# Second score pass without its mask matmuls, with GpSimd zeroing the entries above the diagonal

## The chip, the cores and the metric

One core of one Trainium2 chip runs the kernel. The metric is device time in microseconds; of several runs the median counts. The engines are called as the profile calls them: PE (TensorE's matmuls), PEld (its weight loads), DVE (VectorE), ACT (ScalarE), POOL (GpSimd) and SP (the queue that issues most DMAs). PSUM is the memory that matmuls write, in eight banks; SBUF is the memory the other operands lie in.

## What is computed

The input `x` has 2 sequences of 1024 rows of 256 numbers. It is normalised, and two branches read the result: causal attention with 16 heads of 16 numbers, and a mixture of 32 experts (each token uses 4, at most 128 tokens per expert) beside a shared expert. Cut to what matters:

```python
scores = jnp.einsum('bhqd,bhkd->bhqk', q, k) * SCALE + rel * alibi_slopes
causal_mask = pos[None, :] > pos[:, None]
scores = jnp.where(causal_mask[None, None], -jnp.inf, scores)
attn = jnp.maximum(jax.nn.softmax(scores, axis=-1), 1e-10)
attended = jnp.einsum('bhqk,bhkd->bhqd', attn, v)
s = attended @ out_w.T + out_b
x = x + s * silu(moe_and_shared_expert(xn))
```

The floor of 1e-10 also holds above the diagonal. The kernel adds it as 1e-10 times the sum of all values (the tile `UL`), and therefore needs, for each probability p, the number max(p - 1e-10, 0): zero above the diagonal.

## The kernel before, in words

After a prologue of about 118 us (transposes, projections, routing) the kernel goes through 32 units. Unit u is one head of one sequence in the attention branch, and expert u in the other branch. The work is written out as phases: `phase(it, k)` exists once for each engine, and each engine runs its phases k = -2 to 32 in program order, mostly in a loop that holds four of them. An engine that meets a wait holds up all that stands behind it in its own program. Three units are in work in phase k:

- Unit k+2 has its first score pass. PE's `pass1` computes the scores of one tile of 128 queries against all keys up to the diagonal, with the mask added by a matmul of the identity `IDB` with `MQ` (L730). DVE's `row_max` (L1263) takes the maximum, ACT's `exp1` (L1003) the sum of exponentials. A tile is one step s = 0 to 7.
- Unit k+1 has its softmax shift worked out on POOL in `chain` (L1452 to L1482): 13 small operations from the row sums `LSUM`, in the middle of which ACT takes one exponential, `exp_seed` (L1018, into `LEX`). The result is transposed by PE (`c_transpose`, step 5), copied by DVE and written by DMA into the query operand in `STACKS`, where the second pass of the next phase reads it.
- Unit k has its second score pass with keys as rows. In step s PE's `pass2` first writes the mask into the diagonal block of 128 columns (L756: identity times `MK`, with `MK` at -1e30 above the diagonal), and then adds the scores (L760). ACT's `exp2` (L1012) writes the probabilities into `PB` (two buffers, for even and odd units), DVE's `clamp` (L1269) subtracts 1e-10 and takes the maximum with zero. PE's `values` multiplies `PB` by the values: batch 0 (tiles of s = 0 to 6) in step 0 of the next phase, batch 1 (s = 7) in step 2 of it.

The other branch runs between these steps on the same engines: expert k+2 on PE in L807, L822 and L832, the shared expert in L853 and L861. In step 1 of a phase PE runs `expert_down` (L832) behind `values`; ACT then runs `weigh` (L1054), which reads what L832 wrote, and right behind it `exp_seed`. So the second half of POOL's `chain` waits, through ACT, for PE's step 1.

POOL's program for a phase is, in this order: `chain(k+1)`, `scatter` (L1555, an indirect DMA), `prepare_values` (L1508), `gather` (L1515 and L1519, an indirect DMA, up to expert 31), then in one phase of four `copy_scales` and `add_shared` (L1536, L1544), and in another of four `copy_block` (L1528, L1530). Its waits are written with `hold`, which waits for a semaphore and counts up a second one.

Of the kernel before, what the change touches and what calls it, by code (L numbers as in the profile page):

```python
# [18 lines left out]
BF16 = mybir.dt.bfloat16  # L19
# [6 lines left out]
P = 128  # L26
# [67 lines left out]
def value_order(batch):  # L94

    queues = {c: [(s, c) for s in VALUE_BATCH[batch] if step_tile(s) <= NQ - 1 - c] for c in range(4)}
    filled = {c: 0 for c in queues}
    order = []
    while any(queues.values()):
        c = min((c for c in queues if queues[c]), key=lambda c: (filled[c], -c))  # L100
        s, _ = queues[c].pop(0)
        filled[c] += 2 if c >= step_tile(s) else 1
        order.append((s, c))
    return order


def build(nc, x, in_proj, in_b, out_w, out_b, slopes, w_norm, w_router, w_gate, w_up, w_down,
          sw_gate, sw_up, sw_down, w_sg, out):
    ctx = ExitStack()
    with ctx:  # L110
        def sb(name, shape, dt=F32):
            return ctx.enter_context(nc.sbuf_tensor(name, shape, dt))

        def sem(name):
            return ctx.enter_context(nc.semaphore(name))
# [52 lines left out]
        IDF = sb("IDF", [P, P])  # L168
        IDB = sb("IDB", [P, P], BF16)
        MQ = sb("MQ", [P, P], BF16)  # L170
        MK = sb("MK", [P, P], BF16)
        LT = sb("LT", [P, P], BF16)
        ONEB = sb("ONEB", [P, P], BF16)
        SL = sb("SL", [H, 1])
# [119 lines left out]
        p2_ready = sem("p2_ready")  # L294
        exp2_done = sem("exp2_done")
        clamp_done = sem("clamp_done")
        pv_done = sem("pv_done")
        v_ready = sem("v_ready")
        o_evacuated = sem("o_evacuated")
# [58 lines left out]
        def hold(eng, semaphore, count):  # L358

            eng.wait_ge(semaphore, count)  # L360
            eng.sem_inc(held, 1)


        def unit(it, k, per=1, add=0):

            return it * (SLOTS * per) + (per * k + add)
# [230 lines left out]
        def _(pe):  # L597
# [3 lines left out]
                return bank(n)  # L601

            pe.wait_ge(w_loaded, 32)
            pe.wait_ge(mask_ready, 5)

            for m in range(4):
                o = begin(W0 + m)
# [130 lines left out]
            def pass2(it, k, s, ahead):  # L738

                j = step_tile(s)  # L740
                slot = k % SLOTS
                base = (P2_BANK if ahead else P2_LATE)[s] * 512
                if s == 0:
                    pe.wait_ge(c_rows_ready, unit(it, k, 48, 48))
                if s == 4 and ahead:

                    pe.wait_ge(exp1_done, unit(it, k, NQ, AHEAD + 4))

                if ahead or (s == 0 and not is_last(it, k)):
                    pe.wait_ge(exp2_done, unit(it, k, NQ, s))  # L750
                else:
                    pe.wait_ge(exp1_done, UNITS * NQ)
                    pe.wait_ge(exp2_done, unit(it, k, NQ, s - 1))
                w = P * (NQ - j)
                key = KS[slot][0:ROWS, j * P:(j + 1) * P]
                pe.matmul(psf[:, base:base + P], IDB[:, :], MK[:, :],  # L756
                          start=True, stop=False, skip_group_check=True)
                for c0 in reversed(range(0, w, 512)):
                    c1 = min(c0 + 512, w)
                    ins = pe.matmul(psf[:, base + c0:base + c1], key, QS[slot][0:ROWS, j * P + c0:j * P + c1],  # L760
                                    start=(c0 > 0), stop=True, skip_group_check=True)
                ins.then_inc(p2_ready, 1)

            def values(it, k, batch):

                par = k % 2
                if batch == 0:

                    pe.wait_ge(o_evacuated, unit(it, k))
                    pe.wait_ge(v_ready, unit(it, k, 1, 1))  # L770
                    pe.wait_ge(c_turned, unit(it, k, 1, 2) if exists(it, k + 1) else UNITS)
                pe.wait_ge(clamp_done, unit(it, k, NQ, VALUE_BATCH[batch][-1] + 1))
                for s, c in value_order(batch):
                    j, far = step_tile(s), NQ - 1 - c
                    probs = PB[:, par, prob_offset(s):prob_offset(s) + (s + 1) * P].rearrange("p (t q) -> p t q", q=P)
                    o = PSB[32 * c:32 * c + 32, O_BANK, 0:2 * P].rearrange("p (t q) -> p t q", q=P)
                    v = VH[:, par, j, :]
                    if c >= j:
                        ins = pe.matmul(o, v, probs[:, c - j:far - j + 1:far - c, :],  # L779
                                        start=False, stop=(j == 0), skip_group_check=True)  # L780
                    else:
                        ins = pe.matmul(o[:, 1, :], v, probs[:, far - j, :],  # L782
                                        start=(far == j), stop=False, skip_group_check=True)
                ins.then_inc(pv_done, 1)
# [603 lines left out]
        def _(pool):  # L1388
# [2 lines left out]
            link(pool.memset(IDF[:, :], 0.0))  # L1391
            link(pool.memset(IDB[:, :], 0.0))
            link(pool.memset(MQ[:, :], 0.0))
            link(pool.memset(MK[:, :], 0.0))
            link(pool.memset(ONEB[:, :], 1.0))
            link(pool.memset(LT[:, :], 1.0))
            link(pool.memset(B3[:, :], 0.0))
# [6 lines left out]
            pool.affine_select(out=MQ[:, :], in_=MQ[:, :], compare_op=ALU.is_ge, fill=MASK, base=0,  # L1404
                               pattern=[[-1, P]], channel_multiplier=1).then_inc(mask_ready, 1)

            pool.affine_select(out=MK[:, :], in_=MK[:, :], compare_op=ALU.is_ge, fill=MASK, base=0,
                               pattern=[[1, P]], channel_multiplier=-1).then_inc(mask_ready, 1)

            pool.affine_select(out=LT[:, :], in_=LT[:, :], compare_op=ALU.is_gt, fill=0.0, base=0,  # L1410
                               pattern=[[1, P]], channel_multiplier=-1).then_inc(mask_ready, 1)
            pool.memset(ONER, 1.0).then_inc(alibi_ready, 1)
# [5 lines left out]
            pool.iota(IO32[:, :], [[1, E]], base=0, channel_multiplier=0,  # L1418
                      allow_small_or_imprecise_dtypes=True).then_inc(const_ready, 1)

            pool.wait_ge(mask_ready, 5)
            for c in range(4):
                ins = pool.tensor_copy(SEL[:, :, c, 0:DH], IDF[:, :].rearrange("p (k d) -> p k d", d=DH))
                if c < 3:
# [17 lines left out]
            pool.memset(VH[:, :, :, :], 0.0).then_inc(const_ready, 1)  # L1442
            pool.wait_ge(xn_ready, NT)

            def chain(it, k):

                par = k % 2
                n = unit(it, k)
                lsum, cc = LSUM[:, par, :], CC[:, :]
                t, a = CR[:, 0, :], CR[:, 1, :]  # L1450
                hold(pool, exp1_done, unit(it, k, NQ, NQ))
                pool.tensor_scalar(LNS[:, :], lsum.bitcast(I32), LN_SLOPE, LN_BASE, ALU.mult, ALU.add)\  # L1452
                    .then_inc(seed_ready, 1)
                hold(pool, seed_ready, n + 1)
                if k >= 1:

                    hold(pool, c_turned, n)
                pool.tensor_tensor(cc, NEGM[:, par, :], LNS[:, :], ALU.add).then_inc(c_chain, 1)

                hold(pool, seed_exp, n + 1)  # L1460
                pool.tensor_tensor(t, lsum, LEX[:, :], ALU.mult).then_inc(c_chain, 1)  # L1461
                hold(pool, c_chain, unit(it, k, 11, 2))
                pool.tensor_scalar(t, t, -1.0, None, ALU.add).then_inc(c_chain, 1)
                hold(pool, c_chain, unit(it, k, 11, 3))
                pool.tensor_scalar(a, t, -1 / 3, 0.5, ALU.mult, ALU.add).then_inc(c_chain, 1)
                hold(pool, c_chain, unit(it, k, 11, 4))
                pool.tensor_tensor(a, a, t, ALU.mult).then_inc(c_chain, 1)
                hold(pool, c_chain, unit(it, k, 11, 5))
                pool.tensor_scalar(a, a, -1.0, None, ALU.add).then_inc(c_chain, 1)
                hold(pool, c_chain, unit(it, k, 11, 6))  # L1470
                pool.tensor_tensor(a, a, t, ALU.mult).then_inc(c_chain, 1)
                hold(pool, c_chain, unit(it, k, 11, 7))
                pool.tensor_tensor(cc, cc, a, ALU.add).then_inc(c_chain, 1)

                hold(pool, c_chain, unit(it, k, 11, 8))
                pool.tensor_copy(C3[:, 0, :], cc).then_inc(c_chain, 1)
                hold(pool, c_chain, unit(it, k, 11, 9))
                pool.tensor_tensor(t, cc, C3[:, 0, :], ALU.subtract).then_inc(c_chain, 1)
                hold(pool, c_chain, unit(it, k, 11, 10))
                pool.tensor_copy(C3[:, 1, :], t).then_inc(c_chain, 1)  # L1480
                hold(pool, c_chain, unit(it, k, 11, 11))
                pool.tensor_tensor(C3[:, 2, :], t, C3[:, 1, :], ALU.subtract).then_inc(c_parts_ready, 1)  # L1482
# [84 lines left out]
            def phase(it, k):  # L1567

                w = k + LEAD
                if exists(it, k + 1):  # L1570
                    chain(it, k + 1)
                if exists(it, w - 1):
                    scatter(it, w - 1)
                if exists(it, k + 1):
                    prepare_values(it, k + 1)
                if exists(it, w + 1):
                    gather(it, w + 1)
                if exists(it, w) and w % SLOTS == 0:
                    copy_scales(it, w)
                    if w >= SLOTS:  # L1580
                        add_shared(it, w)
                if exists(it, w) and w % SLOTS == SLOTS - 1 and exists(it, w + 1):

                    b, before = aux(it, w - 1, SB)
                    hold(pool, aux_ready[b], before + 1)
                    copy_block(it, w + 1)
# [26 lines left out]
```

## Time and profile before

| | us |
|---|---|
| median of 3 runs | 662.42 |
| lowest and highest | 661.92, 662.72 |
| profiled execution, span from first to last instruction | 661.1 |
| PE, busy | 577.8 (87%) |
| ACT, busy | 454.4 (69%) |
| DVE, busy | 469.4 (71%) |
| POOL, busy | 264.7 (40%) |
| L756 (mask matmuls of the second pass), 256 of them | 57.3 in sum, mean 224 ns |
| L1269 (clamp), 256 of them | 114.8 in sum, mean 458 ns |

The profiled execution gives its span alone as its time; the median of the runs lies 1.3 us above it. The duration of a matmul in the profile holds its way through the array, so that matmuls overlap in the listing: what one takes from PE's time is the distance between two starts. Spans on POOL are rough; starts and the ends of runs of instructions are better read than single durations. The granted clock of PE is given as a share of 2.4 GHz.

### The profile page before, as it was taken

What the parts mean: (1) busy time and instruction counts of PE and PEld (TensorE: products, weight loads), DVE (VectorE), ACT (ScalarE), POOL (GpSimd) and SP (SyncE); (2) the same over time, 40 slices, a digit from 0 to 9 for tenths busy, and PEclk for the clock granted to TensorE, in tenths of its full rate; (3) what the DMA queues carried; (4) which work ended last, traced back from release to release, by engine and by line L of the source; (5) the groups of instructions that cost most, each with busy time, mean ns of one, the idle gap of its engine ahead of it and who ended that gap; (6) DMA issues with size and microseconds to landing.
All of it is one profiled execution on the core that took longest, in us unless ns stands there. A gap on an engine that the chain in (4) does not pass through costs nothing.

```text
span 661.1 us, 17857 instructions
## 1 busy us (share of the span) xinstructions
PE 577.8 (87%) x4903; PEld 423.8 (64%) x4904; DVE 469.4 (71%) x1038; ACT 454.4 (69%) x1049; POOL 264.7 (40%) x628
## 2 busy tenths in 40 slices
PE   1698578789988999999999999999998999999575
PEld 1694237566766766766777667766776777667354
DVE  5988955476677767776777777677767766777247
ACT  2321664367787778888888888788888888888350
POOL 7620000233553445445544554454445455543200
PEclk9859879697999999999999999999999999999798
DMA  8990366532334334334434343344335433421374
GB/s 252 165 267 32 104 175 185 150 87 63 87 85 104 82 92 95 88 86 109 98 87 89 82 98 94 89 88 99 88 89 105 101 85 82 72 50 21 105 251 175
DMA packets 80658, 72.01 MB, mean 109 GB/s; under 512 B 18098, under 2 KB 71028, under 8 KB 80628
## 3 DMA queue, kind: packets, MB, share of 16 engines
q1 hardware_dynamic: 72580, 60.91, 33.8%
q0 software_dynamic: 8048, 10.75, 10.7%
q8 instruction: 13, 0.21, 0.1%
q14 instruction: 17, 0.14, 0.1%
HBM read 48.34 MB, written 23.07 MB: 108 GB/s over the span
## 4 chain that ended last, share of the span: by engine, by line
PE 59%; ACT 13%; issue 8%; DVE 8%; DMA 6%; SPq 3%; ACTq 1%; POOL 0%; DVEq 0%; POOLq 0%
PE PSB L822 8%; PE PSB L760 8%; PE PSB L861 7%; PE PSB L734 6%; PE PSB L782 5%; ACT PB L1012 5%; ACT PSB L1003 5%; PE PSB L832 4%; PE PSB L779 4%; PE PSB L756 4%; PE PSB L853 3%; PE PSB L730 3%; DMA STACKS<-CT 2%; PE PSB L883 2%; PE PSB L635 2%
## 5 line engine op out<-in xcount | busy, mean ns | idle before, releaser
L1263 DVE TENSOR_REDUCE NEGM<-PSB 128x1 f32<-128x1024 f32 (+7 forms) x256 | 192.1, 751 | 71.2 <-PE PSB L734 60.9
L1003 ACT ACTIVATE PSB<-PSB,NEGM 128x1024 f32<-128x1024 f32 (+7 forms) x256 | 183.5, 717 | 30.9 <-DVE NEGM L1263 30.8
L1012 ACT ACTIVATE PB<-PSB 128x128 f32<-128x128 f32 (+7 forms) x256 | 166.6, 653 | 54.8 <-PE PSB L760 43.1
L1269 DVE TENSOR_SCALAR PB<-PB 128x128 f32<-128x128 f32 (+7 forms) x256 | 114.8, 458 | 50.3 <-ACT PB L1012 47.5
L734 PE MATMUL PSB<-STACKS 111*128 111x512 bf16 (+3 forms) x384 | 107.5, 335 | 0.0
L760 PE MATMUL PSB<-STACKS 111*128 111x512 bf16 (+3 forms) x384 | 104.7, 327 | 0.0
L756 PE MATMUL PSB<-MK,IDB 128*128 128x128 bf16 x256 | 57.3, 224 | 29.2 <-ACT PSB L1003 16.2
L779 PE MATMUL PSB<-PB,VH 128*32 128x256 f32 x640 | 69.0, 387 | 0.0
L756 PEld LDWEIGHTS PSB<-MK,IDB 128*128 128x128 bf16 x256 | 24.7, 97 | 63.7 <-ACT PB L1012 29.0
L1555 POOL DMA_INDIRECT moe_rows<-YE,IDX x32 | 53.8, 1680 | 29.5 <-issue 29.5
L1515 POOL COPY IDX<-TABS 128x2 int32 (+1 forms) x32 | 27.9, 871 | 80.1 <-DVE VS L1254 80.1
L730 PE MATMUL PSB<-MQ,IDB 128*128 128x128 bf16 x256 | 58.7, 229 | 1.2 <-ACT PSB L1003 0.6
L782 PE MATMUL PSB<-PB,VH 128*32 128x128 f32 x1024 | 56.8, 280 | 0.1
L1519 POOL DMA_INDIRECT XES<-xf_rows,IDX x32 | 40.7, 1273 | 32.5 <-POOL IDX L1515 28.7
L1003 ACT ACTIVATION_READ_ACCUMULATOR PSB<-PSB,NEGM 128x1 f32 x256 | 52.9, 206 | 0.0
L782 PEld LDWEIGHTS PSB<-PB,VH 128*32 128x32 f32 x1024 | 48.1, 111 | 4.1 <-issue 0.9
L861 PE MATMUL PSB<-SWD,HS 128*128 128x256 f32 x192 | 50.6, 391 | 0.0
L1461 POOL TENSOR_TENSOR CR<-LSUM,LEX 128x8 f32<-128x8 f32 x32 | 6.5, 202 | 108.3 <-ACT LEX L1018 108.3
L861 PEld LDWEIGHTS PSB<-SWD,HS 128*128 128x128 f32 x192 | 34.3, 188 | 13.4 <-issue 8.6
L760 PEld LDWEIGHTS PSB<-STACKS 111*128 111x128 bf16 x384 | 32.7, 99 | 12.6 <-issue 0.7
L779 PEld LDWEIGHTS PSB<-PB,VH 128*32 128x32 f32 x640 | 34.5, 110 | 6.8 <-issue 6.4
L730 PEld LDWEIGHTS PSB<-MQ,IDB 128*128 128x128 bf16 x256 | 25.0, 98 | 21.2 <-issue 8.9
(193 smaller groups left out, 1225.1 us busy)
## 6 DMA issues: line engine op xcount, KB each, us to landing
STACKS<-q_parts SPq DMA_DIRECT2D x192, 32.0 KB, 1.8
STACKS<-k_parts SPq DMA_DIRECT2D x192, 32.0 KB, 1.8
WG<-in_L_ffn_w_gate_dram SPq DMA_DIRECT2D x32, 176.0 KB
WU<-in_L_ffn_w_up_dram SPq DMA_DIRECT2D x32, 176.0 KB
WDS<-in_L_ffn_w_down_dram SPq DMA_DIRECT2D x32, 176.0 KB
q_parts<-PB SPq DMA_DIRECT2D x8, 384.0 KB, 2.6
XN<-in_L_attn_qkv_dram SPq DMA_DIRECT2D x4, 512.0 KB, 5.8
moe_rows<-XN SPq DMA_DIRECT2D x1, 2048.0 KB, 8.7
```

What stands on the lines that cost most here:

```text
L730: pe.matmul(psf[:, base + i * P:base + w], IDB[:, :], MQ[:, :], start=True, stop=False, skip_group_check=True)
L734: ins = pe.matmul(psf[:, base + c0:base + c1], q, KS[slot][0:ROWS, c0:c1], start=(c1 < w), stop=True, skip_group_check=True)
L756: pe.matmul(psf[:, base:base + P], IDB[:, :], MK[:, :], start=True, stop=False, skip_group_check=True)
L760: ins = pe.matmul(psf[:, base + c0:base + c1], key, QS[slot][0:ROWS, j * P + c0:j * P + c1], start=(c0 > 0), stop=True, skip_group_check=True)
L779: ins = pe.matmul(o, v, probs[:, c - j:far - j + 1:far - c, :], start=False, stop=(j == 0), skip_group_check=True)
L782: ins = pe.matmul(o[:, 1, :], v, probs[:, far - j, :], start=(far == j), stop=False, skip_group_check=True)
L861: ins = pe.matmul(o[:, 0:D], HS[0:m, ch, which * P:(which + 1) * P], SWD[0:m, ch, :], start=(ch == 0), stop=(ch == NF - 1))
L1003: act.activation(sc, sc, ACT.Exp, bias=NEGM[:, par, i:i + 1], accum_out=LSUM[:, par, i:i + 1]).then_inc(exp1_done, 1)
L1012: act.activation(PB[:, k % 2, prob_offset(s):prob_offset(s) + (s + 1) * P], psf[:, base:base + (s + 1) * P], ACT.Exp).then_inc(exp2_done, 1)
L1263: dve.tensor_reduce(NEGM[:, par, i:i + 1], psf[:, base:base + (i + 1) * P], AX_X, ALU.max, negate=True).then_inc(max_ready, 1)
L1269: dve.tensor_scalar(p, p, FLOOR, 0.0, ALU.subtract, ALU.max).then_inc(clamp_done, 1)
L1555: pool.indirect_dma_start(out=moe_rows, out_offset=bass.IndirectOffsetOnAxis(ap=IDX[:, slot, 1:2].bitcast(U32), axis=0), in_=YE[:, par, :] ...
```

## The change

`MK`, its preparation and the mask matmul L756 go. `pass2` writes all its columns afresh, so the order of its two halves is turned, too. Above the diagonal the probabilities in the diagonal block then come out of `exp2` and the clamp as whatever the unmasked scores give. A new function `cut` on POOL sets them to zero behind the clamp with one `affine_select` on 128x128 numbers in `PB` for each step, and PE's `values` waits for it (`probs_cut`). In POOL's program the cuts of steps 0 to 6 stand behind `gather` (and behind `add_shared` where there is one), and the cut of step 7 stands in the next phase between the first and the second half of the chain, which is split into `chain_seed` and `chain` for it.

```diff
@@ pass2
-                pe.matmul(psf[:, base:base + P], IDB[:, :], MK[:, :],
-                          start=True, stop=False, skip_group_check=True)
-                for c0 in reversed(range(0, w, 512)):
+                for c0 in range(0, w, 512):
                     c1 = min(c0 + 512, w)
                     ins = pe.matmul(psf[:, base + c0:base + c1], key, QS[slot][0:ROWS, j * P + c0:j * P + c1],
-                                    start=(c0 > 0), stop=True, skip_group_check=True)
+                                    start=True, stop=True)
@@ values
                 pe.wait_ge(clamp_done, unit(it, k, NQ, VALUE_BATCH[batch][-1] + 1))
+                pe.wait_ge(probs_cut, unit(it, k, NQ, VALUE_BATCH[batch][-1] + 1))
@@ gpsimd
-            link(pool.memset(MK[:, :], 0.0))
-            pool.affine_select(out=MK[:, :], in_=MK[:, :], compare_op=ALU.is_ge, fill=MASK, base=0,
-                               pattern=[[1, P]], channel_multiplier=-1).then_inc(mask_ready, 1)
+            def cut(it, k, s):
+                hold(pool, clamp_done, unit(it, k, NQ, s + 1))
+                p = PB[:, k % 2, prob_offset(s):prob_offset(s) + P]
+                pool.affine_select(out=p, in_=p, compare_op=ALU.is_ge, fill=0.0, base=0,
+                                   pattern=[[1, P]], channel_multiplier=-1).then_inc(probs_cut, 1)
-            def chain(it, k):
+            def chain_seed(it, k):
                 hold(pool, exp1_done, unit(it, k, NQ, NQ))
...
                 pool.tensor_tensor(cc, NEGM[:, par, :], LNS[:, :], ALU.add).then_inc(c_chain, 1)
+            def chain(it, k):
                 hold(pool, seed_exp, n + 1)
...
@@ gpsimd phase
                 if exists(it, k + 1):
+                    chain_seed(it, k + 1)
+                if exists(it, k - 1):
+                    cut(it, k - 1, NQ - 1)
+                if exists(it, k + 1):
                     chain(it, k + 1)
                 if exists(it, w - 1):
                     scatter(it, w - 1)
...
                     copy_scales(it, w)
                     if w >= SLOTS:
                         add_shared(it, w)
+                if exists(it, k):
+                    for s in range(NQ - 1):
+                        cut(it, k, s)
                 if exists(it, w) and w % SLOTS == SLOTS - 1 and exists(it, w + 1):
```

## Rows read from the trace of the kernel before

**Rows 1.** Page, part 4: shares of the chain that ended last.
```profile
PE 59%; ACT 13%; issue 8%; DVE 8%; DMA 6%; SPq 3%; ACTq 1%; POOL 0%; DVEq 0%; POOLq 0%
```

**Rows 2.** Timeline, PE: start us, us, engine, line, operation, count; idle before and releaser.
```profile
382.01 0.43 PE L782 MATMUL PSB<-PB,VH 128*32 128x128 f32 x8
...
390.09 0.23 PE L756 MATMUL PSB<-MK,IDB 128*128 128x128 bf16 x1 [0.77 <-ACT PSB L1003]
...
396.73 0.23 PE L756 MATMUL PSB<-MK,IDB 128*128 128x128 bf16 x1
396.80 0.22 PE L760 MATMUL PSB<-STACKS 111*128 111x128 bf16 x1
396.95 0.43 PE L782 MATMUL PSB<-PB,VH 128*32 128x128 f32 x8
...
399.24 1.03 PE L832 MATMUL PSB<-WDS,HE 88*128 88x256 f32 x4
...
428.06 0.42 PE L782 MATMUL PSB<-PB,VH 128*32 128x128 f32 x8
```

**Rows 3.** Timeline, POOL: the ends of three phases, the starts of two chains' second halves.
```profile
381.69 1.34 POOL L1544 DMA_DIRECT2D moe_rows<-XNT  x1
...
386.35 0.20 POOL L1461 TENSOR_TENSOR CR<-LSUM,LEX 128x8 f32<-128x8 f32 x1 [2.58 <-ACT LEX L1018]
...
395.20 1.35 POOL L1519 DMA_INDIRECT XES<-xf_rows,IDX  x1 [1.00 <-POOL IDX L1515]
...
401.28 0.20 POOL L1461 TENSOR_TENSOR CR<-LSUM,LEX 128x8 f32<-128x8 f32 x1 [3.50 <-ACT LEX L1018]
...
424.41 1.10 POOL L1519 DMA_INDIRECT XES<-xf_rows,IDX  x1 [1.00 <-POOL IDX L1515]
425.52 0.88 POOL L1528 CAST XFH<-XFT 128x512 fp32r x1
```

**Rows 4.** Timeline, ACT, behind PE's step 1 of the phase at 396.95.
```profile
400.53 0.47 ACT L1054 ACTIVATE YE<-PSB,XES 128x256 f32<-128x256 f32 x1 [0.71 <-PE PSB L832]
400.90 0.20 ACT L1018 ACTIVATE LEX<-LNS 128x8 f32<-128x8 f32 x1
```

**Rows 5.** Timeline, POOL: two affine selects of the prologue, two chain operations.
```profile
4.28 0.29 POOL L1399 TENSOR_SCALAR_AFFINE_SELECT IDF<-IDF 128x128 f32<-128x128 f32 x1 [0.25 <-POOL OEV L1398]
4.53 0.28 POOL L1401 TENSOR_SCALAR_AFFINE_SELECT IDB<-IDB 128x128 bf16<-128x128 bf16 x1
...
388.87 0.20 POOL L1473 TENSOR_TENSOR CC<-CC,CR 128x8 f32<-128x8 f32 x1 [0.18 <-POOL CR L1471]
...
397.58 0.20 POOL L1458 TENSOR_TENSOR CC<-NEGM,LNS 128x8 f32<-128x8 f32 x1 [0.28 <-POOL LNS L1452]
```

**Rows 6.** Waits: engine, line, releaser; us in total, times, longest.
```profile
POOL CR L1461 <- ACT LEX L1018: 108.3, 32, 4.7
```

**Rows 7.** Timeline, DVE: the clamps of steps 4 (389.25) and 6 (394.97).
```profile
389.25 0.42 DVE L1269 TENSOR_SCALAR PB<-PB 128x512 f32<-128x512 f32 x1
...
394.97 0.62 DVE L1269 TENSOR_SCALAR PB<-PB 128x896 f32<-128x896 f32 x1
```

**Rows 8.** Timeline, POOL: the same cast beside a clamp and alone.
```profile
389.24 0.48 POOL L1476 CAST C<-CC 128x8 bf16<-128x8 f32 x1 [0.17 <-POOL CC L1473]
...
418.99 0.19 POOL L1476 CAST C<-CC 128x8 bf16<-128x8 f32 x1 [0.17 <-POOL CC L1473]
```

**Rows 9.** Stretches A:B: length, busy time of each engine, PEclk, DMA, GB/s.
```profile
148.95:155.77 6.82, 6.61 (x27) 4.89 (x28) 3.16 (x6) 4.80 (x12) 1.90 (x10) 0.50 0.35 96
619.99:626.81 6.82, 3.25 (x44) 2.44 (x45) 1.55 (x3) 1.90 (x3) 1.77 (x2) 0.50 0.69 177
155.80:619.90 464.10, 437.40 (x4166) 321.28 (x4164) 337.38 (x689) 376.96 (x897) 221.91 (x542) 1.00 0.38 85
```

**Rows 10.** Timeline, PE, the idle times beside these falls of the clock.
```profile
149.16 0.29 PE L756 MATMUL PSB<-MK,IDB 128*128 128x128 bf16 x1 [1.93 <-DMA STACKS<-CT]
...
618.97 0.23 PE L801 MATMUL PSB<-IDB,C 128*24 128x128 bf16 x1 [2.88 <-POOL C L1482]
```

More of the change, by code:

```diff
@@ L170, in build @@
         MQ = sb("MQ", [P, P], BF16)
-        MK = sb("MK", [P, P], BF16)
         LT = sb("LT", [P, P], BF16)
@@ L296, in build @@
         clamp_done = sem("clamp_done")
+        probs_cut = sem("probs_cut")
         pv_done = sem("pv_done")
@@ L603, in _ @@
             pe.wait_ge(w_loaded, 32)
-            pe.wait_ge(mask_ready, 5)
+            pe.wait_ge(mask_ready, 4)
             for m in range(4):
@@ L1419, in _ @@
                       allow_small_or_imprecise_dtypes=True).then_inc(const_ready, 1)
-            pool.wait_ge(mask_ready, 5)
+            pool.wait_ge(mask_ready, 4)
             for c in range(4):
@@ L1449, in chain @@
                 lsum, cc = LSUM[:, par, :], CC[:, :]
-                t, a = CR[:, 0, :], CR[:, 1, :]
                 hold(pool, exp1_done, unit(it, k, NQ, NQ))
@@ L1458, in chain @@
                 pool.tensor_tensor(cc, NEGM[:, par, :], LNS[:, :], ALU.add).then_inc(c_chain, 1)
+            def chain(it, k):
+                n = unit(it, k)
+                lsum, cc = LSUM[:, k % 2, :], CC[:, :]
+                t, a = CR[:, 0, :], CR[:, 1, :]
                 hold(pool, seed_exp, n + 1)
```

## The prediction

> **What bounds the kernel now.** I read the chain of waits first: PE holds 59% of it, ACT 13%, POOL 0% [rows 1]. So what POOL does is free today, and what PE is spared can count. Next I read one phase of the loop on PE's timeline. It takes about 15 us (386.35 to 401.28 on POOL) [rows 3], PE stands still only for some 0.8 us of it in one piece (the wait at 390.09) [rows 2], and its clock is at full speed from 155.8 to 619.9 [rows 9]. Third, POOL's timeline, since the change gives it work. POOL has idle time, 108 us in sum, but all of it in one place: the second half of the chain waits 32 times for ACT's exponential [rows 6], 3.4 us each time. The end of its phase is another matter. There `gather` ends at 396.55 (395.20 + 1.35) in one phase and `add_shared` at 383.03 (381.69 + 1.34) in another [rows 3], while PE's `values` start at 396.95 and 382.01 [rows 2]. POOL ends its phase 0.4 us before PE's next step 0, or 1.0 us behind it.
>
> **What goes.** A mask matmul takes 0.07 us of PE from start to start (396.73 to 396.80) [rows 2], not the 0.22 us of its duration. The next matmul would start that much earlier. 256 x 0.07 = 18 us is the most that this can give, nothing the least. As PE holds 59% of the chain [rows 1] and not all of it, I take about that share if PE stays the bound: 11 us. The turned order of the halves costs nothing, as the columns are the same. The lost preparation of `MK` lies in the prologue, beside loads that PE waits for anyway.
>
> **What is added: 256 cuts on POOL.** The prologue has the same instruction on 128x128 f32: 0.29 us, the next one starting 0.25 us behind it [rows 5]. Each cut has a `hold` before it that is already met, as the clamp of step 6 ends at 395.59 [rows 7] and `gather` at 396.55. What a met `hold` costs shows in two chain operations: 0.28 us of gap with two holds against 0.18 with one [rows 5], so 0.10 us, hidden or not. The distance from cut to cut lies between 0.25 (hidden) and 0.39 us (0.29 + 0.10, nothing overlaps). I take 0.30, nearer to the back-to-back row. Seven cuts then take 6 x 0.30 + 0.29 = 2.1 us (1.8 to 2.6). The signal to PE takes another 0.18 us, as from one chain operation to the next [rows 5]. A cut cannot be hidden in that wait for ACT's exponential [rows 6]: that wait lies behind `chain_seed`, and the cuts of steps 0 to 6 stand before it, behind `gather`. Only the eighth (step 7) falls into it, at no cost.
>
> **The wait this adds.** PE may start `values` only 2.27 us after POOL's `gather` or `add_shared`:
> - phase with `add_shared`: 383.03 + 2.27 = 385.30 against 382.01, 3.29 us late;
> - ordinary phase (two of four): 396.55 + 2.27 = 398.82 against 396.95, 1.87 us late;
> - phase with `copy_block`: `gather` ends at 425.51, the cuts come next and `copy_block`, which started at 425.52, behind them [rows 3]; 427.78 against 428.06 [rows 2], not late.
>
> Behind `values` in PE's program stand step 1's score matmuls and `expert_down`; for the latter waits ACT's `weigh` (400.53), behind that comes `exp_seed` (400.90) [rows 4], and for that waits POOL's chain at 401.28 [rows 3]. From the start of `values` to this point it is 4.33 us. Then POOL has chain, scatter, copies and gather to do, none of it with idle time that could shrink: 10.2 us (386.35 to 396.55) [rows 3], then the cuts again. So the delay closes a ring: POOL 10.2 + cuts 2.1 + signal 0.18 + PE and ACT 4.3 = 16.8 us against 15.0. What was lost in one phase is not caught up in the next.
>
> The phases 1 to 28, in which `gather` stands before the cuts, make seven turns of four: 7 x 3.29 + 14 x 1.87 = 49 us, less 21 x 0.06 for the mask of step 1 inside the ring and 7 x 0.28 where PE is still the later one (it may use its saved masks there): 46 us. At the end of the kernel POOL has nothing else to do and the cuts follow the clamps in time. With a full clock the span would be 661.1 + 46 = 707 us. The median of the runs lies 1.3 us above the profiled span, hence 708.
>
> **The clock.** In the new waits PE stands idle for 1.9 to 3.3 us, and some 0.3 us more since it arrives without its masks: 2.2 and 3.6 us. Twice in the second-pass part an idle time of this size was followed by 6.8 us at 0.50, the 1.2 GHz level: 1.93 us idle up to 149.16 with the fall at 148.95, and 2.88 us up to 618.97 with the fall at 619.99 [rows 9, 10]. The 0.77 us of a normal phase never did that [rows 2, 9]. In the ring PE works from 396.95 to 400.27 without a break, about 3.2 us without the last matmul's way through the array. At half the clock this part costs again what of it is left when the clock falls: from 3.2 us (fall 0.2 before the end of the wait) down to 2.2 us (1.0 behind it). I take 2.4, and a fall in all seven of the long waits and in ten of the 14 shorter ones: 17 x 2.4 = 41 us. The bounds are 0 and 21 x 3.2 = 67. What runs slowly behind `exp_seed` costs nothing, as PE has 2 us to spare there. 708 + 41 = 749 us.
>
> **POOL beside DVE.** A cast of the chain takes 0.48 us where it starts beside a clamp of 0.42 us, and 0.19 alone [rows 7, 8]: POOL waits for the clamp to end. In the ordinary phase the cuts lie between clamps (the next, of step 7, comes behind the following phase's first maximum). In the phase with `add_shared` they come later and can meet it; I leave that at nothing and put it into the upper end.
> The Trainium skill (SBUF — State Buffer, "Who interferes with whom") says that a VectorE instruction in a two-port mode and a GpSimd instruction lock each other out for the whole instruction, whoever starts first. The trace agrees in the cast (0.48 against 0.19 us). By this rule each of the seven phases with `add_shared` would lose up to a whole clamp, some 0.6 us or 4 us in all, and the sum would be 753.
>
> **The rivals.**
> 1. *The cuts are late, but the clock holds*: 708 us. For it: both falls of the clock lie in the ramp at the start and the end, where PE also had smaller gaps around; the loop has none. Against it: the idle times asked for are as long or longer than those two.
> 2. *Faster*: the cuts find room, PE stays the bound, and the masks on the path go: 662.4 - 11 = 651 us. For it: POOL is busy for 40% only, and 8 x 0.3 us fits into 3.4 us of idle time. It decides at the point where the seven cuts end before PE reaches `values`: they would have to take under 0.3 us in all in an ordinary phase, or POOL's `gather` would have to end 2 us earlier than its rows show. Against it: the order of POOL's program.
> 3. *Dearer cuts*: 0.39 us from cut to cut gives 0.54 us more in each of 21 late phases, and 0.26 us in the seven that now just fit, 13 us; with all falls of the clock at their full price (67 instead of 41) it comes to 788 us. For it: POOL's spans stretch beside clamps [rows 8], by up to 0.3 us.
>
> **Chances and numbers.** Late cuts with a falling clock 0.58 (749 us); late cuts at full clock 0.22 (708; with the cheapest cuts 701); dearer cuts 0.11 (from 770 up); faster 0.07 (651); some mixture that comes out even 0.02. The likeliest case gives 749 us. The range goes from 700, the full clock with the cheapest cuts, to 775, half way into the dear case. A change under 0.2% (1.3 us) can't be told from none here; faster 0.07, same 0.02, slower 0.91, as only rival 2 lies on the other side.
>
> **What will show it.** The waits should show PE's `values` (L782's line) released by POOL's `cut`, some 20 times, with 1.9 to 3.6 us each, and the chain of waits should hold POOL's lines. POOL's wait for `LEX` should stay near 3 us, now with `cut` of step 7 inside it. The start of `values` should lie 2.3 us behind the end of `gather` or `add_shared`, and 4.3 us (full clock) or 6 to 7.5 us (half) before the chain's second half. PEclk should show fives in the 40 slices between 160 and 700 us if the clock falls, nines if rival 1 holds. I am wrong if no such wait of PE on POOL appears, if the cuts are spread between other work of POOL, or if the phases stay at 15 us.

## The result and the profile after

The changed kernel takes 720.92 us (median of four runs, 714.22 to 722.56) against 662.17 us before (660.49 to 662.72, beside it on the same chip): 1.091 times as long, 95% interval 1.0865 to 1.0955 (the two medians alone give 1.0887). Ratios leave out a run that lies over 1.5% above the fastest of its kernel, which is one run here, in experiment 5. The profiled execution took 720.59 us with a span of 719.0 us, 57.9 more than before.

The page of the changed kernel: the PEclk row, the chain's shares by engine, the first entries of its row by line are `POOL PB L1444` (the cut) and `PE PSB L781` (`values`), and the group of the cuts.
```profile
PEclk9879798999999998998999999999999999999798
PE 39%; issue 18%; POOL 15%; DVE 9%; DMA 9%; ACT 4%; POOLq 3%; SPq 2%; ACTq 0%; DVEq 0%
L1444 POOL TENSOR_SCALAR_AFFINE_SELECT PB<-PB 128x128 f32<-128x128 f32 x256 | 76.0, 467 | 13.3 <-DVE PB L1268 12.2
```
Where POOL held nothing of the chain and PE 59% [rows 1], POOL now has 15% and PE 39%. The waits of the changed kernel (engine, line, releaser; us in total, times, longest) name the place:
```profile
POOL CR L1467 <- ACT LEX L1017: 96.3, 32, 6.2
...
PE PSB L781 <- POOL PB L1444: 48.3, 23, 3.6
...
POOL PB L1444 <- DVE PB L1268: 12.2, 8, 4.0
```
A wait of PE that did not exist is 48 us long. POOL still idles 96 us at the old place [rows 6]: the time that POOL has to spare lies behind the cuts of steps 0 to 6, where they can't use it.

Two phases on POOL's timeline of the changed kernel (start, length, line, operation, count, idle before): one with `add_shared`, then an ordinary one.
```profile
393.29 0.20 POOL L1467 TENSOR_TENSOR CR<-LSUM,LEX 128x8 f32<-128x8 f32 x1 [1.64 <-ACT LEX L1017]
...
402.08 1.36 POOL L1525 DMA_INDIRECT XES<-xf_rows,IDX  x1 [1.01 <-issue]
...
403.68 1.32 POOL L1550 DMA_DIRECT2D moe_rows<-XNT  x1
404.51 2.69 POOL L1444 TENSOR_SCALAR_AFFINE_SELECT PB<-PB 128x128 f32<-128x128 f32 x7
...
407.92 0.29 POOL L1444 TENSOR_SCALAR_AFFINE_SELECT PB<-PB 128x128 f32<-128x128 f32 x1
413.25 0.20 POOL L1467 TENSOR_TENSOR CR<-LSUM,LEX 128x8 f32<-128x8 f32 x1 [5.04 <-ACT LEX L1017]
...
422.26 1.09 POOL L1525 DMA_INDIRECT XES<-xf_rows,IDX  x1 [1.02 <-issue]
423.37 1.75 POOL L1444 TENSOR_SCALAR_AFFINE_SELECT PB<-PB 128x128 f32<-128x128 f32 x7
...
429.54 0.20 POOL L1467 TENSOR_TENSOR CR<-LSUM,LEX 128x8 f32<-128x8 f32 x1 [3.04 <-ACT LEX L1017]
```
Seven cuts take 1.75 us in the ordinary phase, 0.25 from one to the next, and 2.69 us behind `add_shared`. PE's timeline has the answer to each (the phase with `add_shared` first):
```profile
403.68 0.23 PE L758 MATMUL PSB<-STACKS 111*128 111x128 bf16 x1 [0.20 <-DMA STACKS<-CT]
407.35 0.43 PE L781 MATMUL PSB<-PB,VH 128*32 128x128 f32 x8 [3.45 <-POOL PB L1444]
...
408.04 0.64 PE L781 MATMUL PSB<-PB,VH 128*32 128x128 f32 x4
...
410.94 1.28 PE L831 MATMUL PSB<-WDS,HE 88*128 88x256 f32 x4
...
425.26 0.43 PE L781 MATMUL PSB<-PB,VH 128*32 128x128 f32 x8 [1.53 <-POOL PB L1444]
```
On ACT's timeline, in the phase with `add_shared`, `weigh` and `exp_seed` close the ring as before [rows 4]:
```profile
412.50 0.47 ACT L1053 ACTIVATE YE<-PSB,XES 128x256 f32<-128x256 f32 x1 [0.94 <-PE PSB L831]
412.87 0.20 ACT L1017 ACTIVATE LEX<-LNS 128x8 f32<-128x8 f32 x1
```
From `values` to the chain's second half it is 4.28 us in the ordinary phase (425.26 to 429.54) and 5.90 in the other (407.35 to 413.25), where four matmuls of `values` take 0.64 us at 408.04 (0.39 in experiment 9 below). Stretches of that phase and of the whole loop (A:B, length, busy time and count of PE, PEld, DVE, ACT, POOL, then PEclk, DMA share, GB/s):
```profile
404.60:408.03 3.43, 0.68 (x23) 0.71 (x27) 1.95 (x5) 1.21 (x2) 3.06 (x11) 1.00 0.92 159
408.03:411.43 3.40, 3.40 (x35) 2.37 (x28) 0.46 (x1) 0.25 (x1) 0.18 (x1) 0.50 0.21 56
411.43:420.00 8.57, 7.74 (x61) 5.53 (x60) 6.01 (x12) 7.23 (x18) 3.88 (x13) 1.00 0.24 71
160.00:650.00 490.00, 416.59 (x3672) 295.46 (x3669) 324.59 (x650) 356.82 (x846) 271.83 (x731) 0.96 0.35 79
```
PE stood still, the clock fell to 0.50 (1.2 GHz) 0.7 us after it had work again, and stayed there 3.4 us. Before, this stretch had full speed throughout [rows 9]. A mean of 0.96 means that (1 - 0.96) x 2 x 490 = 39 us ran at half speed; the trace has ten such falls there, one of them 6.8 us long: one in each of the seven phases with `add_shared`, three in the first 13 of the 14 ordinary ones. The fourteenth, whose `values` start at 650.89 behind a wait of 2.88 us, has an eleventh (650.4 to 653.8).

### The profile page after: what moved, and what is told of

Read it like the earlier page. It is cut to its first block, busy times and chain, and to the rows that moved or that the text cites. A ratio compares the mean times of both kernels' runs of the same rounds, so it can differ in the third digit from the quotient of the medians.

```text
span 719.0 us, 18103 instructions
## 1 busy us (share of the span) xinstructions
PE 583.8 (81%) x4647; PEld 416.0 (58%) x4648; DVE 475.7 (66%) x1038; ACT 457.3 (64%) x1049; POOL 336.5 (47%) x882
## 4 chain that ended last, share of the span: by engine, by line
PE 39%; issue 18%; POOL 15%; DVE 9%; DMA 9%; ACT 4%; POOLq 3%; SPq 2%; ACTq 0%; DVEq 0%
POOL PB L1444 6%; PE PSB L781 6%; PE PSB L860 5%; PE PSB L778 4%; PE PSB L831 4%; PE PSB L734 4%; DMA moe_rows<-YE,IDX 4%; PE PSB L821 3%; PE PSB L758 3%; PE PSB L882 2%; PE PSB L635 2%; POOL VH L1514 2%; POOLq L360 2%; PE PSB L730 2%; DVE WDS L1197 1%
## 5 line engine op out<-in xcount | busy, mean ns | idle before, releaser
L1268 DVE TENSOR_SCALAR PB<-PB 128x128 f32<-128x128 f32 (+7 forms) x256 | 119.6, 476 | 47.4 <-ACT PB L1011 45.8
L758 PE MATMUL PSB<-STACKS 111*128 111x512 bf16 (+3 forms) x384 | 106.2, 333 | 30.4 <-ACT PSB L1002 17.5
L734 PE MATMUL PSB<-STACKS 111*128 111x512 bf16 (+3 forms) x384 | 109.9, 342 | 0.0
L781 PE MATMUL PSB<-PB,VH 128*32 128x128 f32 x1024 | 69.0, 312 | 49.9 <-POOL PB L1444 48.3
L781 PEld LDWEIGHTS PSB<-PB,VH 128*32 128x32 f32 x1024 | 56.3, 123 | 55.0 <-issue 53.7
L1444 POOL TENSOR_SCALAR_AFFINE_SELECT PB<-PB 128x128 f32<-128x128 f32 x256 | 76.0, 467 | 13.3 <-DVE PB L1268 12.2
L778 PE MATMUL PSB<-PB,VH 128*32 128x256 f32 x640 | 81.2, 433 | 0.0
L1561 POOL DMA_INDIRECT moe_rows<-YE,IDX x32 | 56.0, 1749 | 29.9 <-issue 29.9
L778 PEld LDWEIGHTS PSB<-PB,VH 128*32 128x32 f32 x640 | 39.8, 120 | 11.7 <-DVE PB L1268 9.3
L674 PE MATMUL PSB<-XNT,WIT 128*128 128x512 f32 x64 | 32.6, 661 | 6.7 <-DVE TABS L1217 6.5
```

What stands on the lines that cost most here:

```text
L734: ins = pe.matmul(psf[:, base + c0:base + c1], q, KS[slot][0:ROWS, c0:c1], start=(c1 < w), stop=True, skip_group_check=True)
L781: ins = pe.matmul(o[:, 1, :], v, probs[:, far - j, :], start=(far == j), stop=False, skip_group_check=True)
L1268: dve.tensor_scalar(p, p, FLOOR, 0.0, ALU.subtract, ALU.max).then_inc(clamp_done, 1)
L1444: pool.affine_select(out=p, in_=p, compare_op=ALU.is_ge, fill=0.0, base=0, pattern=[[1, P]], channel_multiplier=-1).then_inc(probs_cut, 1)
L1561: pool.indirect_dma_start(out=moe_rows, out_offset=bass.IndirectOffsetOnAxis(ap=IDX[:, slot, 1:2].bitcast(U32), axis=0), in_=YE[:, par, :] ...
```

## The experiments

All times are medians; a ratio is to the kernel before in the same set of runs. "Late" is the start of `values` behind the chain's second half of the same phase, compared with before: 10.70 us in the phase with `add_shared` (371.31 to 382.01), 10.6 and 10.5 in the ordinary two, 11.9 in the phase with `copy_block`. The first of these starts on POOL's timeline of the kernel before:
```profile
371.31 0.20 POOL L1461 TENSOR_TENSOR CR<-LSUM,LEX 128x8 f32<-128x8 f32 x1 [3.75 <-ACT LEX L1018]
```

**1. The masks go, nothing comes.** Edit: the changed kernel without its two calls of `cut` (not shown) and without PE's wait for them. Nothing zeroes the entries above the diagonal then.
```diff
-                pe.wait_ge(probs_cut, unit(it, k, NQ, VALUE_BATCH[batch][-1] + 1))
```


> Neither mask matmuls nor cuts (the entries above the diagonal stay unmasked in the second pass, so the attention is not the causal one). Theory 1, the late cuts make the loss: about 651 us (645 to 660), phases of 14.6 us, no wait of PE on POOL, clock full in the loop. Rival, taking the masks off PE makes it idle more and its clock fall by itself: over 665 us with falls of the clock between 200 and 600 us.

651.65 us (648.73 to 653.84), ratio 0.9883 (0.9837 to 0.9928). The masks alone are worth 1.2%; the gain of the change exists, and all its loss, some 68 us (1.0910 - 0.9883, of 660), comes with the cuts.

**2. The cuts come, the masks stay.** The changed kernel gets the mask matmul and the preparation of `MK` (not shown) back.
```diff
+                pe.matmul(psf[:, base:base + P], IDB[:, :], MK[:, :],
+                          start=True, stop=False, skip_group_check=True)
```


> The mask matmuls stay, the cuts and their wait are added (the whole cost without the gain). Theory 1: as slow as the change or up to 3 us slower, 717 to 728 us, since PE stands waiting where it could have saved the masks. Rival, the masks' removal is part of the loss: well under 710 us.

717.89 us (716.80 to 720.22), ratio 1.0889 (1.0854 to 1.0924), against 1.0910 for the change: no difference. 256 matmuls that are worth 1.2% where PE is the bound are worth nothing where it waits. The two parts of the change do not add up.

**3. The cuts run, and nobody reads them.** They work on a tile of their own (in bf16), so that `values` need not wait; the entries above the diagonal stay as they are, as in experiment 1.
```diff
-                pe.wait_ge(probs_cut, unit(it, k, NQ, VALUE_BATCH[batch][-1] + 1))
...
-                pool.affine_select(out=p, in_=p, compare_op=ALU.is_ge, fill=0.0, base=0,
+                if k >= 1:
+                    hold(pool, probs_cut, unit(it, k, NQ, s - 7))
+                pool.affine_select(out=SCR[:, s, :], in_=IDB[:, :], compare_op=ALU.is_ge, fill=0.0, base=0,
```


> The cuts stay at their place on POOL behind the same wait for the clamp, but work on a tile of their own (bf16, 128x128, 0.28 us as in the prologue), and PE's values don't wait for them (so the entries above the diagonal stay unmasked). Theory 1, only PE's wait makes the loss: 650 to 658 us, as without cuts. Rival, POOL's work itself is the loss (the chain seed comes later, POOL and DVE lock each other out): 690 us or more, with longer clamps or a later exponential seed.

653.83 us (653.12 to 653.89), ratio 0.9919 (0.9889 to 0.9949). POOL does the same 256 cuts, with one more wait before each, and its interval overlaps that of experiment 1. On its timelines, in a phase with `add_shared`, POOL and then PE:
```profile
373.58 1.33 POOL L1551 DMA_DIRECT2D moe_rows<-XNT  x1
374.42 2.71 POOL L1445 TENSOR_SCALAR_AFFINE_SELECT SCR<-IDB 128x128 bf16<-128x128 bf16 x7
...
378.20 0.20 POOL L1468 TENSOR_TENSOR CR<-LSUM,LEX 128x8 f32<-128x8 f32 x1
```
```profile
373.67 0.23 PE L759 MATMUL PSB<-STACKS 111*128 111x128 bf16 x1 [0.20 <-DMA STACKS<-CT]
373.92 0.43 PE L781 MATMUL PSB<-PB,VH 128*32 128x128 f32 x8
```
The cuts end at 377.13 and `values` start at 373.92. POOL's work of up to 2.7 us fits into its idle time; it is the signal's place in time that costs.

**4. Wider cuts.** Each cut covers its whole tile (128 to 1024 columns).
```diff
-                p = PB[:, k % 2, prob_offset(s):prob_offset(s) + P]
+                p = PB[:, k % 2, prob_offset(s):prob_offset(s) + (s + 1) * P]
...
-                                   pattern=[[1, P]], channel_multiplier=-1).then_inc(probs_cut, 1)
+                                   pattern=[[1, (s + 1) * P]], channel_multiplier=-1).then_inc(probs_cut, 1)
```


> Each cut goes over its whole tile, 128 to 1024 columns, with the same result: 28 blocks of 128 in the seven cuts instead of 7. If a further block takes about 0.1 us (128 elements at POOL's rate in casts of 352), the seven cuts end 2.2 us later, and theory 1 gives 2.2 us for each of some 28 phases, now those with copy_block too: 721 + 62 = 783 us, 770 to 800. Rival, cuts are hidden and something else holds PE: under 735 us.

824.54 us (823.01 to 825.15), ratio 1.2507 (1.2468 to 1.2547): more than expected. The rows of its waits, two clamps beside the cuts in a phase with `add_shared`, and a stretch of its loop:
```profile
PE PSB L781 <- POOL PB L1444: 79.5, 24, 5.0
PE PSB L781 <- DVE PB L1268: 43.1, 8, 5.8
```
```profile
369.93 4.18 DVE L1268 TENSOR_SCALAR PB<-PB 128x1024 f32<-128x1024 f32 x2
```
```profile
160.00:750.00 590.00, 445.42 (x3687) 316.51 (x3689) 379.14 (x649) 356.86 (x847) 366.91 (x739) 0.89 0.30 66
```
Seven cuts took 4.0 to 5.0 us instead of 1.75 to 2.7. The second row of waits holds the seven phases with `add_shared` and one more: the profile names a clamp there that ends 0.1 us after the last cut (374.11 and 374.02), though batch 0 of `values` waits only for the clamps to step 6 and for the cuts. As delays alone that is 2.4 us more in seven phases, 2.75 in 14 and 1.8 in seven, 68 us. Of the other 36 us of the 104 between the two kernels, 28 lie in the stretches from `values` to the chain's second half, which are long in all phases but one: the clock at 0.89 over 590 us means 130 us at half speed instead of 39. The last 8 us were not traced. What was missed is that longer waits brought many more falls.

**5. The same cuts, before `add_shared`.** Three lines of POOL's phase are moved.
```diff
+                if exists(it, k):
+                    for s in range(NQ - 1):
+                        cut(it, k, s)
                 if exists(it, w) and w % SLOTS == 0:
                     copy_scales(it, w)
```


> The seven cuts come before copy_scales and add_shared instead of behind them, right behind gather. Theory 1: in the seven phases with add_shared the last cut ends at 10.15 + 1.75 = 11.9 us behind the chain's second half instead of 14.0, values start at 12.0, 2 us earlier, and PE's stall there falls from 3.5 to 1.4 us, so that the clock falls in few phases: 721 - 7 x 2 - some 5 x 1.6 = 699 us (692 to 708). Rival, the cuts' place in these phases doesn't matter since add_shared's issue holds POOL elsewhere: within 5 us of the change.

693.99 us (687.24 to 697.79), ratio 1.0452 (1.0407 to 1.0498). POOL and PE in a phase with `add_shared`:
```profile
396.64 1.75 POOL L1444 TENSOR_SCALAR_AFFINE_SELECT PB<-PB 128x128 f32<-128x128 f32 x7
...
398.48 1.28 POOL L1550 DMA_DIRECT2D moe_rows<-XNT  x1
```
```profile
398.54 0.42 PE L781 MATMUL PSB<-PB,VH 128*32 128x128 f32 x8 [1.46 <-POOL PB L1444]
```
Ahead of the clamps the seven cuts take 1.75 us in the phases with `add_shared`, too, PE waits 1.5 us instead of 3.5, and this phase has the ordinary phase's length (16.3 us). The loop of this trace has four falls of the clock in place of eleven.

**6. `gather` and the cuts right behind the chain.** `scatter`, `prepare_values` and `copy_scales` come after them, `add_shared` one phase later.
```diff
                 if exists(it, k + 1):
                     chain(it, k + 1)
+                if exists(it, w - 1) and w % SLOTS == 1 and w > SLOTS:
+                    add_shared(it, w - 1)
+                if exists(it, w + 1):
+                    if exists(it, w - 1):
+                        hold(pool, ye_ready, unit(it, w, 1, 0))
+                    gather(it, w + 1)
+                if exists(it, k):
+                    for s in range(NQ - 1):
+                        cut(it, k, s)
...
```


> POOL's phase in another order: chain, gather, seven cuts, then scatter and prepare_values; add_shared moves behind the chain of the next phase. The same work on POOL, but the cuts end when the clamp of step 6 allows (9.2 us behind the chain's second half, plus 0.5), before PE wants values (10.4). Theory 1, the cuts' lateness is all of the loss: 653 us (650 to 660), no wait of PE on the cuts but for about 0.2 us in phases with add_shared. Rival, POOL has no room for 256 more instructions in any order (the seed of the next chain or the scatter come late instead): 670 us or more.

660.37 us (657.83 to 662.55), ratio 1.0013 (0.9991 to 1.0035): no difference from before, and neither of the two figures. Its waits:
```profile
POOL PB L1444 <- DVE PB L1268: 37.1, 32, 2.2
...
POOL CR L1467 <- ACT LEX L1017: 20.6, 20, 2.0
...
PE PSB L778 <- POOL PB L1444: 7.0, 13, 0.8
```
PE's wait at the start of `values` (L781) is gone, and with it all falls of the clock between 160 and 600 us. But the cut of step 6 now stands early and waits for its clamp, 37 us of POOL's time, and in place of 96 us only 21 are left at the chain. The cut of step 7 comes late for the last part of `values` (L778). And in the phase in which `add_shared` now runs, PE waits for the shift's DMA into `STACKS`:
```profile
392.23 0.23 PE L758 MATMUL PSB<-STACKS 111*128 111x128 bf16 x1 [0.68 <-DMA STACKS<-CT]
```
That is 0.6 to 0.8 us in each of seven phases; experiment 3 has 0.4 us at most in these.

**7. PE kept busy between the cuts.** In the three late phases of four, three spare matmuls follow each of the first six cuts.
```diff
+                if batch == 0 and k % SLOTS != 1:
+                    for s in range(NQ - 2):
+                        pe.wait_ge(probs_cut, unit(it, k, NQ, s + 1))
+                        for _ in range(3):
+                            pe.matmul(PSB[:, O_BANK, 320:448], IDB[:, :], MQ[:, :], start=True, stop=True,
+                                      skip_group_check=True)
```


> The change with three spare 128-column matmuls on PE behind each of the first six cuts, in the phases where values wait, written to unused columns of the output bank and read by nobody. They fill part of PE's wait and move nothing else. If the clock falls because PE is idle in the wait: few or no falls between 160 and 650 us, the stretch from values to the chain's second half 4.3 us in all phases instead of 5.9 in ten, and 721 - 10 x 1.6 = 705 us (701 to 712). Rival, that stretch is long in phases with add_shared for another reason (the DMA, POOL): it stays at 5.9 us there and the time at 717 to 725.

710.88 us (708.15 to 711.76), ratio 1.0789 (1.0755 to 1.0823). The time lies within what was expected, the reason only half: the falls of the ordinary phases are gone, but six of seven stayed in the phases with `add_shared`, where PE is idle before the first cut too (its longest wait there is still 1.6 us).

**8. The zeroes by VectorE.** No cut on POOL. The clamp of the diagonal block becomes (p - 1e-10) and then the minimum with a tile that holds 0 above the diagonal and 1e30 elsewhere; the rest of the tile is clamped as before. In that block an entry can stay at -1e-10 where the clamp gave 0.
```diff
-                dve.tensor_scalar(p, p, FLOOR, 0.0, ALU.subtract, ALU.max).then_inc(clamp_done, 1)
+                ins = dve.scalar_tensor_tensor(out=p[:, 0:P], in0=p[:, 0:P], scalar=FLOOR, in1=MK[:, :],
+                                               op0=ALU.subtract, op1=ALU.min)
+                if s > 0:
+                    ins = dve.tensor_scalar(p[:, P:], p[:, P:], FLOOR, 0.0, ALU.subtract, ALU.max)
+                ins.then_inc(clamp_done, 1)
...
```


> No cuts on POOL; DVE's clamp does the diagonal block by itself, (p - 1e-10) min a tile that is 0 above the diagonal and 1e30 elsewhere, in an instruction of its own, and the other columns as before: seven more DVE instructions in a unit, some 0.2 us each, 1.3 us of DVE in a phase of 14.6 us. Theory 1: no wait on POOL, so near the kernel without masks and cuts: 652 to 660 us. Rival, DVE's longer step becomes the bound (its row maxima, on which ACT waits, come 1.3 us later): 680 us or more.

650.72 us (650.14 to 652.23), ratio 0.9873 (0.9849 to 0.9898): faster than both kernels, and all that the masks can give (experiment 1: 0.9883). The new instruction and the chain by engine:
```profile
L1268 DVE SCALAR_TENSOR_TENSOR PB<-PB,MK 128x128 f32<-128x128 f32 x256 | 73.1, 286 | 42.9 <-ACT PB L1011 42.2
PE 48%; DMA 11%; issue 11%; ACT 10%; DVE 9%; SPq 9%; ACTq 1%; POOL 0%; DVEq 0%; POOLq 0%
```
Each clamp is split in two, and VectorE is busy for 29 us more (497.4 against 468.4 in experiment 1); that cost nothing measurable.

**9. PE kept busy in all late phases.** As 7, with 20 spare matmuls before the first cut's wait in the phases with `add_shared`.
```diff
+                    for _ in range(20 if k % SLOTS == 2 else 0):
+                        pe.matmul(PSB[:, O_BANK, 320:448], IDB[:, :], MQ[:, :], start=True, stop=True,
+                                  skip_group_check=True)
```


> As the run with spare matmuls behind each cut, and 20 more of them (1.1 us at full clock) before the first cut is waited for, in the phases with add_shared alone, where that run still showed falls of the clock. If idle PE is what brings the clock down: no or one fall between 160 and 650 us, the stretch from values to the chain's second half 4.3 us in these phases too instead of 5.2, some 0.9 us x 7 less than that run's 711, 702 to 707 us. Rival, in these phases something else (add_shared's DMA, POOL) stretches it: still 5 us or more there, 709 us or more.

705.97 us (703.03 to 706.26), ratio 1.0695 (1.0653 to 1.0736). The same `values` (L790 here) at 398.88, and two stretches:
```profile
398.88 0.43 PE L790 MATMUL PSB<-PB,VH 128*32 128x128 f32 x8
...
399.77 0.39 PE L787 MATMUL PSB<-PB,VH 128*32 128x256 f32 x2
399.79 0.39 PE L790 MATMUL PSB<-PB,VH 128*32 128x128 f32 x4
```
```profile
395.90:399.10 3.20, 2.63 (x41) 1.90 (x42) 2.23 (x5) 1.21 (x2) 3.09 (x9) 1.00 0.89 162
160.00:650.00 490.00, 455.57 (x4369) 325.87 (x4370) 334.85 (x670) 368.93 (x875) 280.81 (x758) 1.00 0.36 80
```
More work on PE makes the kernel faster: `values` start where they did (14.0 to 14.2 us and 11.9 to 12.0 behind the chain's second half, 13.2 in the last ordinary phase), no fall is left in the loop, and `values` to the chain's second half is 4.28 us in every phase. The late cuts by themselves cost 6.95% (46 us of 660), the clock the remaining 2.15% (1.0910 - 1.0695), some 14 us; by the two spans it is 17.6 us (719.0 - 701.4, the latter of the fastest of its runs).

**10. As 6, with the cut of step 7 ahead of `chain_seed`.**
```diff
+                if exists(it, k - 1):
+                    cut(it, k - 1, NQ - 1)
                 if exists(it, k + 1):
                     chain_seed(it, k + 1)
```


> The reordered POOL program (gather, then cuts) with the cut of step 7 before the seed of the next chain instead of behind it, 0.6 us earlier. That order left 9 us to the kernel without cuts (660 against 652). If the rest is PE's batch 1 of values waiting for this cut (13 waits of up to 0.8 us): 654 us (651 to 657). Rival, the rest is POOL's phase being full, so that the seed and with it the chain come late: the seed is pushed back by the cut, 659 to 664 us.

657.53 us (653.75 to 658.88), ratio 0.9958 (0.9934 to 0.9981): 0.4% under before, between the two figures, and 0.55% under experiment 6, a bit more than half of what that lacks to experiment 3. PE's wait for the last cut is gone from its waits, but POOL's wait for the clamp stayed at 35.9 us and that for `LEX` at 18.9, and PE still waits 0.6 to 0.8 us for `STACKS` in one phase of four. What of this remainder is this DMA, what POOL's order and what the later `scatter` was not separated.

## Why the prediction was right, and where it was off

Forecast 749 us in 700 to 775; measured 720.92. The side, the place and the mechanism were right; two terms of the sum, one term left at nothing and the worth of the masks were mis-sized.

**The ring: right.** In the ordinary phase it was to be 10.2 + cuts 2.1 + 0.18 + 4.33 = 16.8 us. Measured: from the chain's second half at 413.25 `gather` ends after 10.10 us (422.26 + 1.09), cuts 1.75 from there on, signal 0.14 (425.12 to 425.26), and 4.28: 16.3 us (413.25 to 429.54). The phase with `copy_block` was to be on time and is (16.2 to 16.3 us as before). That the loss is the wait, and not POOL's work, is shown by experiment 3, and that it is the wait's place by experiment 5.

**The cuts: 0.25 us each, not 0.30.** The hold before each, already met, is hidden altogether: the distance is that of the prologue's two [rows 5], the lower bound. An ordinary phase is 1.4 us late, not 1.87.

**POOL beside DVE: not nothing.** In the phase with `add_shared` the seven cuts take 0.94 us longer than in the ordinary one, while the clamps of the next steps, 0.82 us in the same place before, take 1.15:
```profile
405.44 1.15 DVE L1268 TENSOR_SCALAR PB<-PB 128x1024 f32<-128x1024 f32 x2
```
The clamps of the kernel before, and the one ordinary phase (the fourteenth) in which the cuts meet these clamps without any `add_shared`, POOL and then DVE:
```profile
383.69 0.82 DVE L1269 TENSOR_SCALAR PB<-PB 128x1024 f32<-128x1024 f32 x2
```
```profile
648.28 2.46 POOL L1444 TENSOR_SCALAR_AFFINE_SELECT PB<-PB 128x128 f32<-128x128 f32 x7
```
```profile
649.67 0.91 DVE L1268 TENSOR_SCALAR PB<-PB 128x1024 f32<-128x1024 f32 x2
```
Cuts and clamps hold each other up both ways; before, a clamp held up the cast [rows 7, 8] (the clamp at 389.25 there is that of step 3). The Trainium skill (SBUF — State Buffer, "Who interferes with whom") states that a VectorE instruction in a two-port mode and a GpSimd instruction shut each other out; the trace agrees, 2.69 and 2.46 against 1.75 us and 1.15 against 0.82. By that sentence the prediction had given 0.6 us a phase, and left it out of its sum. It did not show, as a second small error covered it: the first cut starts 0.5 us before `add_shared`'s record ends (404.51 against 405.00). `values` were to be 3.29 us late, and are 3.4 (14.06 us behind the chain's second half, 393.29 to 407.35, instead of 10.70): that this came out is luck.

**The delays in sum: right.** 46 us were foretold, hence 708 with a full clock. Experiment 9 is this case: 705.97, and 46 us above its own kernel before; by the spans of the two traces it is 40 (701.4 - 661.1). Measured in the changed kernel, 7 x 3.4 + 13 x 1.4 + 2.7 for the fourteenth ordinary phase = 45 us.

**The masks: right in kind, too large in size.** Where PE stays the bound, 11 us were foretold and 7.2 measured (658.89 - 651.65, experiment 1). That 651.65 meets rival 2's 651 is luck: the kernel before took 658.89 in that set of runs, not 662.4. Where PE waits, the masks are worth nothing: experiment 2.

**The clock: the step that failed in size.** Its mechanism held (falls in the waits, at 1.2 GHz, none at 0.8 us of idle time; experiments 7 and 9 take them away by giving PE work alone). But "17 x 2.4 = 41 us" was eleven falls, ten of them of 1.4 to 1.6 us and the long one of 2.8: 19 us, as the stretches from `values` to the chain's second half exceed 4.28 us in the trace, and some 14 by the medians of experiment 9. Both factors came from two rows. The falls of before lasted 6.8 us [rows 9], so all PE work that was left of the ring was taken to run slowly; ten of the eleven here lasted 3.4 us (408.03 to 411.43 above), and 3.4 us at half speed lose 1.7 us at most. And a wait of some 1.5 us mostly brought no fall: the ordinary phases have four in 14, three behind the 12 waits of 1.4 to 1.6 us and one behind that of 2.88, where ten were taken because a wait of 2.2 us was expected. The cheaper cuts thus saved twice, and the 22 to 27 us too many in this term are most of the 28 between 749 and 721.

**The rivals.** Dearer cuts (788) did not come by 0.39 us a cut, though experiment 4 shows their slope: more delay, and with it more falls. Rival 1 (708) fails by the eleven falls. Rival 2 (651) decides where it said it would: in experiment 6 `gather` ends some 3 us earlier, and PE's wait at the start of `values` is gone, though other waits (experiments 6 and 10) take the gain back.

## What to carry to other kernels

Look not at how busy the helping engine is but at where in its order of work the result would come: POOL was idle for half of the span and still 1.4 to 3.5 us late in 21 of 28 phases, because its idle time lay behind another wait. Work that is put between a producer and a consumer is best tried on the engine that produces: here VectorE did the same in 0.29 us per block inside the clamp that PE waited for anyway, and kept the whole gain. And a delay of PE has a second price, its clock, that grows with the length of the wait; whether a stall costs its own time only, a few spare matmuls in the stall will tell.

## What the runs showed of the hardware that was not expected

- An affine select of 128x128 f32 on POOL runs every 0.25 us with a met wait before each one; in experiment 4, with clamps beside a part of them, 896 columns took 1.19 us on average and 1024 took 1.04.
- Selects and VectorE's clamps hold each other up in both directions: 1.75 to 2.69 us for seven selects, 0.82 to 1.15 for two clamps, and 4.18 for these two beside the wide selects of experiment 4.
- In the phases with late cuts a fall of the clock lasted 3.4 us in ten cases of eleven (6.8 in the other and in [rows 9]); the one shown began when PE had been at work again for 0.7 us (407.35 to 408.03). In the changed kernel the eight waits of 2.75 to 3.61 us all brought one, the 12 of 1.4 to 1.6 us three. The length of the wait alone does not decide: in experiment 5 a wait of 2.87 us brought none (`values` at 629.06) and one of 0.94 us, shortly behind another of 0.70, brought one (214.09).
- Spare matmuls in a stall, some 500 in the loop (7 x 20 + 21 x 18), kept the clock at full speed from 160 to 650 us and left the start of `values` in its phase where it was (experiment 9: 14.0 to 14.2 and 11.9 to 12.0 us behind the chain's second half).
